# First attention of a two-block decoder kernel: next step's scores and selects moved into the present step, with work shifted between engines

### Which function is being tuned?

```python
x = x + tanh(g_xattn[0]) * _L0_xattn_ref(_layernorm(x), ctx, ctx)      # the change acts here
x = x + tanh(g_ffn[0])   * _L0_ffn_ref(_layernorm(x), ...)             # router, 8 experts, shared expert
x = x + tanh(g_xattn[1]) * _L1_xattn_ref(_layernorm(x), ctx, lens, ...)
x = x + tanh(g_ffn[1])   * _L1_ffn_ref(_layernorm(x), ...)

def _L0_xattn_ref(q, k, v):                 # 16 heads of 16 features
    scores = einsum('bqhd,bkhd->bhqk', qh, kh) / sqrt(16)
    qi = arange(256)[:, None] + (64 - 256)
    causal = arange(64)[None, :] <= qi      # the first 192 queries see no key: all scores equal
    scores = where(causal, scores, -10000.0)
    return einsum('bhqk,bkhd->bqhd', softmax(scores), vh)

def _L1_xattn_ref(...):                     # its image keys and values come from ctx as well
    k_img = rms_norm(ctx_img @ w_k_img.T + b_k_img, g_k_img)
    v_img = ctx_img @ w_v_img.T + b_v_img
```

### What was edited?

The steps of the first attention are reordered. Within step i TensorE now makes the queries' transpose and the scores of step i + 1 first, ScalarE evicts them ahead of the exponential of step i, and GpSimd masks them while step i is still under way; the output of step i is computed in step i on TensorE and added to `x` by VectorE one step later. The spread keys `a_kb` have two buffers, so that GpSimd prepares them two steps ahead. The values `v1` are no longer multiplied by a mask on VectorE: they are zeroed once at the start, and ScalarE copies only the heads of each half. The low parts of weight chunks 0 to 3 are all computed by GpSimd, where VectorE had taken chunks 1 and 3. The means go through bank 3, the attended rows through the second half of bank 5. The statistics of the second group of four row tiles are taken before the low parts of the first.

```diff
--- before.py
+++ after.py
@@ -191,7 +191,7 @@
         ra = [r4[0]]
         ctxt = sb("ctxt", [P, 2, NG, 3 * SK], F32, ra)
-        a_kb = sb("a_kb", [P, 2, 2, 256], F32, ra)
+        a_kb = sb("a_kb", [P, 2, 2, 2, 256], F32, ra)
         quad = sb("quad", [P, 4], F32, ra)
         kv_raw = sb("kv_raw", [P, 2, 2, D], F32, ra)
         bkv = sb("bkv", [P, 4, D], F32, ra)
@@ -507,25 +507,73 @@
                     mm = pe.transpose(bank[4][:, f * P:(f + 1) * P], a_xnb[:, f * P:(f + 1) * P], ident)
                 mm.then_inc(done("a_xt_ps"), 1)
-            def keys_values(k):
+            def keys_a(k):
                 if k == 0:
                     pe.wait_ge(done("kv_in"), 32)
-                wait(pe, done("a_tmp"), 2 * (k - 1))
+                wait(pe, done("kn"), k)
                 for kk in range(2):
                     pe.matmul(bank[6][:, 0:D], ctxt[:, kk, k, 0:P], kv_raw[:, 0, kk, :], start=kk == 0, stop=False)
                 pe.matmul(bank[6][:, 0:D], row0, bkv[:, 0, :], start=False, stop=True).then_inc(done("k_ps"), 1)
-                yield
...
-                yield
+            def values_a(k, e):
+                wait(pe, done("v1_set"), 2 * k)
+                for kk in range(2):
+                    pe.matmul(bank[7][:, e * D:(e + 1) * D], ctxt[:, kk, k, e * SK:e * SK + P], kv_raw[:, 1, kk, :],
+                              start=kk == 0, stop=False)
+                pe.matmul(bank[7][:, e * D:(e + 1) * D], row0, bkv[:, 1, :], start=False, stop=True).then_inc(done("v_ps"), 1)
+            def scores_a(k):
+                wait(pe, done("a_qt"), k + 1)
+                wait(pe, done("a_s"), 2 * k)
+                for f in range(2):
+                    for e in range(2):
+                        if f == 0:
+                            wait(pe, done("a_kb"), 2 * k + e + 1)
+                        for r in range(2):
+                            mm = pe.matmul(bank[r][own[e], f * D:(f + 1) * D], a_qt[own[r], f, e * SK:(e + 1) * SK],
+                                           a_kb[own[r], k % 2, e, f, :], start=True, stop=True)
+                            if f == 1 and e == 1:
+                                mm.then_inc(done("a_s_ps"), 1)
+            def p_turn_a(k):
+                wait(pe, done("a_exp"), k + 1)
+                if k > 0:
+                    pe.wait_ge(done("a_xm"), k)
+                    pe.wait_ge(done("a_mc"), 2 * k)
+                for h in range(2):
+                    wait(pe, done("a_pt"), 2 * (k - 1) + h + 1)
+                    for c in range(4):
+                        cc = 4 * h + c
+                        mm = pe.transpose(bank[2 + h][:, c * P:(c + 1) * P], a_s[:, k % 2, cc * P:(cc + 1) * P], ident)
+                    mm.then_inc(done("a_pt_ps"), 1)
+            def pv_a(k):
+                wait(pe, done("v_in"), 16)
+                wait(pe, done("a_pt"), 2 * k + 2)
+                wait(pe, done("a_at"), k)
+                wait(pe, done("a_tmp"), 2 * k)
+                for c in range(8):
...
+                wait(pe, done("preset"), 1)
+                pe.matmul(bank[3][:, :], avg[:], ctxv[:, 2 * k:2 * k + 2, :], start=True, stop=True).then_inc(done("a_m_ps"), 1)
+            def o_turn_a(k):
+                wait(pe, done("a_at"), k + 1)
+                for f in range(2):
+                    mm = pe.transpose(bank[5][:, D + f * P:D + (f + 1) * P], a_at[:, f, :], ident)
+                mm.then_inc(done("a_o_ps"), 1)
...
             pe.wait_ge(done("setup_in"), 32)
             turn_a(0)
-            for i in range(NG + 1):
...
-                if i == NG:
+            scores_a(0)
+            keys_a(0)
+            values_a(0, 0)
+            values_a(0, 1)
+            for i in range(NG):
+                more = i + 1 < NG
+                if more:
+                    turn_a(i + 1)
+                    values_a(i + 1, 0)
+                    scores_a(i + 1)
+                keys_turn(i)
+                if more:
+                    keys_a(i + 1)
+                p_turn_a(i)
+                if more:
+                    values_a(i + 1, 1)
+                else:
                     rows_turn(0, 0, bank[4])
-                elif i > 0:
...
-                    mm.then_inc(done("a_o_ps"), 1)
+                    rows_turn(0, 1, bank[6])
+                pv_a(i)
+                o_turn_a(i)
...
@@ -1070,60 +1081,79 @@
                 wait(act, done("b_lt_ps"), g)
                 act.activation(lgt[:], bk[:, :], ACT.Copy).then_inc(done("b_lgt"), 1)
+            def scores_out(k):
+                for r in range(2):
+                    wait(act, done("a_s_ps"), 2 * k + r + 1)
+                    if r == 0:
+                        wait(act, done("a_pt_ps"), 2 * (k - 1))
+                        wait(act, done("a_sm"), k - 1)
+                    act.activation(a_s[:, k % 2, :].rearrange("p (f r k) -> p f r k", f=2, r=2)[:, :, r, :], halves(bank[r]), ACT.Copy)                       .then_inc(done("a_s"), 1)
...
+            def values_out(k):
+                act.wait_ge(done("v_ps"), 2 * (k + 1))
+                act.wait_ge(done("preset"), 2)
+                for e in range(2):
+                    src = bank[7][own[e], :].rearrange("p (b h s c) -> p b h s c", b=2, s=2, c=HD)[:, :, :, e, :]
+                    dst = v1[own[e], 2 * k:2 * k + 2, :].rearrange("p b (h s c) -> p b h s c", s=2, c=HD)[:, :, :, e, :]
+                    act.activation(dst, src, ACT.Copy).then_inc(done("v1_set"), 1)
...
+            def means_out(k):
+                for e in range(2):
+                    wait(act, done("a_m_ps"), k + 1)
+                    wait(act, done("a_x"), k)
+                    act.activation(a_out[own[1 - e], e, :], bank[3][own[1 - e], e * D:(e + 1) * D], ACT.Copy)                       .then_inc(done("a_mc"), 1)
             q_out(0)
-            for i in range(NG + 1):
...
-                       .then_inc(done("k_sq"), 1)
+            scores_out(0)
+            act.wait_ge(done("gates_in"), 32)
+            act.activation(gates[:], gates[:], ACT.Tanh).then_inc(done("gates"), 1)
+            keys_square(0)
+            values_out(0)
+            act_split0(act, 0)
+            for i in range(NG):
+                more = i + 1 < NG
+                if more:
+                    q_out(i + 1)
+                    scores_out(i + 1)
+                wait(act, done("a_sub"), i + 1)
+                act.activation(a_s[:, i % 2, :], a_s[:, i % 2, :], ACT.Exp, scale=SCALE).then_inc(done("a_exp"), 1)
+                wait(act, done("kt_ps"), i + 1)
+                if i == 0:
+                    act.wait_ge(done("masks"), 2)
+                act.activation(keys_of(i, 0), left(bank[4]).rearrange("p f (b k) -> p f b k", b=2), ACT.Copy,
+                               scale=parity[:, 0:1]).then_inc(done("kt_hi"), 1)
+                if more:
+                    keys_square(i + 1)
+                else:
+                    late()
+                p_out_a(i)
+                if more:
+                    values_out(i + 1)
+                    act_split0(act, i + 1)
                 else:
                     rows_hi(0, 0, bank[4])
-                if i == 0:
...
-                    late()
+                    rows_hi(0, 1, bank[6])
+                wait(act, done("a_pv_ps"), i + 1)
+                wait(act, done("a_o_ps"), i)
+                act.activation(a_at[:], left(bank[5]), ACT.Copy).then_inc(done("a_at"), 1)
+                means_out(i)
             def xt_out(b, bk):
@@ -1435,7 +1465,8 @@
         def _(dve):
             dve.memset(fill[:], 0.0).then_inc(done("fill"), 1)
-            dve.memset(avg[:], 1.0 / SK).then_inc(done("avg_set"), 1)
+            dve.memset(avg[:], 1.0 / SK).then_inc(done("preset"), 1)
+            dve.memset(v1[:], 0.0).then_inc(done("preset"), 1)
             own_count = [0]
@@ -1492,85 +1523,90 @@
             stats_a(0)
             aggr_a(0)
             norm_a(0)
+            def shift_a(k):
+                v = by_head(a_s[:, k % 2, :], NH)
+                dve.wait_ge(done("a_mx"), k + 1)
+                dve.tensor_tensor(v, v, per_head(a_mx[:]), ALU.subtract).then_inc(done("a_sub"), 1)
...
+            def means_in(k):
+                dve.wait_ge(done("gates"), 1)
+                dve.wait_ge(done("a_m_ps"), k + 1)
+                dve.wait_ge(done("a_mc"), 2 * (k + 1))
+                xs = x_sb[:, GT * k:GT * k + 3:2, :]
+                dve.scalar_tensor_tensor(out=xs, in0=bank[3][:, :].rearrange("p (t d) -> p t d", t=2),
+                                         scalar=gates[:, 0:1], in1=xs, op0=ALU.mult, op1=ALU.add).then_inc(done("a_xm"), 1)
+            def attended_in(k):
+                dve.wait_ge(done("a_ri"), k + 1)
+                dve.wait_ge(done("a_o_ps"), k + 1)
+                for e in range(2):
+                    dve.tensor_tensor(a_out[own[e], e, :].rearrange("p (h e) -> p h e", h=NH),
```

(182 more changed lines are left out.)

53 lines of the change are left out of this document (removed).

### What did one profiled run look like?

How to read it: one execution, slowest core, us unless ns; L and a number is a source line. 1 busy time by engine, 2 the same in 40 slices (tenths; PEclk the granted TensorE clock), 3 DMA queues, 4 the chain that set the end, 5 groups by cost and what they waited for, 6 DMA issues and landing times. The chain is left out here.

```text
span 555.5 us, 8310 instructions
## 1 busy us (share of the span) xinstructions
PE 477.5 (86%) x2688; PEld 373.3 (67%) x2688; DVE 298.1 (54%) x658; ACT 235.6 (42%) x473; POOL 182.7 (33%) x216
## 2 busy tenths in 40 slices
PE   0786789789996999999992968899799999999995
PEld 0454558568774777777782756777678878778784
DVE  2578978573341434434331698898944444443342
ACT  0354445232322554554430358988752333323322
POOL 2555213036561444444434646783210000000000
PEclk9999889999997999999996989999899999999998
DMA  7982045622223243343149201200000001000011
GB/s 283 352 271 57 4 105 125 149 66 87 86 79 103 80 147 124 109 135 116 53 95 194 40 2 29 58 2 2 1 0 1 1 1 38 0 28 11 0 39 38
DMA packets 35126, 43.18 MB, mean 78 GB/s; under 512 B 10800, under 2 KB 29104, under 8 KB 34960
## 3 DMA queue, kind: packets, MB, share of 16 engines
q1 hardware_dynamic: 29824, 26.78, 17.0%
q0 software_dynamic: 4560, 13.54, 8.9%
q10 hardware_dynamic: 704, 2.38, 1.2%
HBM read 26.05 MB, written 16.63 MB: 77 GB/s over the span
## 5 line engine op out<-in xcount | busy, mean ns | idle before, releaser
L2049 POOL DMA_INDIRECT rows_y<-y_e,target x39 | 37.5, 962 | 68.1 <-ACT y_e L1259 67.1
L1410 DVE TENSOR_TENSOR h_sb<-s_sb,wide 128x512 f32<-128x512 f32 x32 | 22.0, 688 | 68.6 <-PE wide L400 53.8
L845 PE MATMUL wide<-wx,xe 128*128 x156 | 55.3, 479 | 1.2 <-ACT xe L1246 1.2
L1018 ACT ACTIVATE s_sb<-wide 128x512 f32<-128x512 f32 x32 | 19.1, 598 | 79.9 <-PE wide L400 79.9
L398 PE MATMUL wide<-f_xt,w_hi 128*128 128x512 f32 (+1 forms) x128 | 51.3, 401 | 0.5 <-DVE f_xt L1359 0.5
L400 PE MATMUL wide<-f_xt,w_lo 128*128 128x512 f32 (+1 forms) x128 | 49.9, 390 | 0.0
L399 PE MATMUL wide<-f_xt,w_hi 128*128 128x512 f32 (+1 forms) x128 | 49.8, 389 | 0.0
L2042 POOL DMA_INDIRECT slots_x<-xn,slot x32 | 31.8, 995 | 45.3 <-DVE slot L1746 27.8
L398 PE MATMUL wide<-xt,ws_hi 128*128 128x512 f32 x88 | 37.5, 427 | 2.9 <-DVE s_sb L1673 2.9
L845 PEld LDWEIGHTS wide<-wx,xe 128*128 128x128 f32 x156 | 30.1, 197 | 12.8 <-issue 3.3
L1221 ACT ACTIVATE s_sb<-wide 128x512 f32<-128x512 f32 x24 | 14.3, 597 | 51.5 <-PE wide L400 43.8
(11 more groups left out here) (237 smaller groups left out, 1208.8 us busy)
## 6 DMA issues: line engine op xcount, KB each, us to landing
slots_x<-fill SPq DMA_DIRECT2D x1, 5070.0 KB, 24.2
x_in<-slots_x SPq DMA_DIRECT2D x19, 260.0 KB, 2.8
stage<-in_ffn_w SPq DMA_DIRECT2D x8, 384.0 KB, 3.4
stage<-in_moe_w SPq DMA_DIRECT2D x6, 384.0 KB, 6.8
x_sb<-rows_y POOLq DMA_DIRECT2D x4, 512.0 KB, 9.0
x_sb<-rows_y POOLq DMA_DIRECT2D x2, 768.0 KB, 8.5
wx<-in_moe_w SPq DMA_DIRECT2D x10, 128.0 KB, 2.5
ctxv<-in_ctx_v ACTq DMA_DIRECT2D x1, 1024.0 KB, 7.6
```

Source lines behind the costliest of these rows:

```text
L845: mm = pe.matmul(bank[i % 2][:, 0:GU], xe[:, i % 3, kk * P:(kk + 1) * P], wx[:, bass.ds(at_expert[i] + kk * GU, GU)], start=kk == 0, stop= ...
L1018: act.activation(s_sb[:, c % 2, :], bank[c % 2][:, :], ACT.Silu).then_inc(done(p + "silu"), 1)
L1410: dve.tensor_tensor(h_sb[:, c % 2, :], s_sb[:, c % 2, :], bank[2 + c % 2][:, :], ALU.mult) .then_inc(done(p + "t"), 1)
L2049: pool.indirect_dma_start(out=rows_y, out_offset=bass.IndirectOffsetOnAxis(ap=target[:, i:i + 1], axis=0), in_=y_e[:, i % 4, :], in_offset ...
```

### What were the times without the change?

| | |
|---|---|
| time, median of 3 runs | 557.72 us (556.2 to 557.98) |
| the profiled execution: time, span | 557.22 us, 555.5 us |
| TensorE busy | 477.5 us (86% of the span) |
| VectorE, ScalarE, GpSimd busy | 298.1, 235.6, 182.7 us |

### Faster or slower?

Run time went down by 1.4%.

The changed kernel takes 548.86 us (median of 4 runs, 548.63 to 550.25), the kernel before 556.96 us in the same comparison. The ratio is 0.9862 with a 95% interval of 0.9831 to 0.9893: 7.7 us faster, between 6.0 and 9.4. The span of the profiled execution falls from 555.5 to 547.3 us.

The account below looks back on a forecast made before the run. The first attention was taken as bound by VectorE and each step's round trip through it. 5.5 + 1.8 + 3.7 - 4.0 - 1.8 = 5.2 us gained there; forecast 552.5 us, range 548.0 to 556.8.

Parts of the forecast that it names:

- VectorE is freed of 5.5 us, and that counts in full: First attention: masked eviction of the values (2.8 us) and two weight splits (2.7 us) leave VectorE, gaining 5.5 us.
- 5.5 us of waits vanish: First attention, VectorE: 1.8 of 5.2 us waiting for selects go, and 3.7 us ahead of the addition of the means.
- 4.0 us are given back, because the exponential stands behind the next step's scores in ScalarE's queue: First attention: sums and the keys' second half come later, costing 1.3 us in each of three steps, 4.0 us.
- 1.8 us are given back by the statistics ahead of the low parts: First attention's end: second row group's statistics move ahead of the low parts that release the router, costing 1.8 us.
- What the attention gains reaches the end nearly whole: Behind the first attention TensorE takes over, 14.08 of 15 us busy, so an earlier attention end should carry through nearly whole.
- The way to a slower kernel: First attention: neighbouring steps wait in in-order queues, ScalarE's above all, some 3 us more in three steps; 561 us; slower 0.11.

### Why was the prediction right, and which of its terms were not?

The main cause of the measured 7.7 us (interval 6.0 to 9.4) is the new order of the steps together with the earlier statistics: VectorE's waits for other engines were filled or went away. With the order alone, all work left on the engines where it was and the statistics in their old place, the kernel gained 3.4 us (2.2 to 4.6); with the statistics alone moved in the old kernel it gained 3.0 us (1.5 to 4.3); with both of these and no work moved between engines it gained 5.0 us (3.6 to 6.3). With VectorE's loads alone moved to the other engines in the old order it gained 0.9 us (0.1 to 1.7). Between VectorE's first maximum over the scores (near 21 us) and the router's first reduction (98.76 us before, 92.29 us after), VectorE's idle time fell from 13.50 to 8.66 us, its busy time only from 64.39 to 62.65 us.

The forecast was faster, 552.5 us in 548.0 to 556.8, and 548.86 us lies inside it, near the fast end. It counted 5.2 us gained at the end of the low parts of the first four row tiles, and these did end 5.2 us earlier, at 68.57 instead of 73.77 us. That agreement is chance. The sum has 3.7 us less work for VectorE up to there (5.5 us moved away, 1.8 us of statistics moved in) and 1.5 us less waiting; in the traces, from the first maximum on, VectorE's busy time fell by 0.74 us and its idle time by 4.57 us. The single terms:

- **VectorE is freed of 5.5 us, and that counts in full** (2.8 us of values, 2.7 us of splits): mis-sized. The same move gained 0.9 us in the old order and 2.7 us in the new one (5.0 to 7.7, with overlapping intervals). The splits brought nothing: with two of them back on VectorE the router started 0.5 us earlier (91.80 against 92.29 us) and the time was the same within the intervals. VectorE's busy time between first maximum and router was even 1.69 us lower with them (60.96 against 62.65 us), because instructions of VectorE beside a GpSimd split had taken longer: a difference 2.47 us and 1.23 us without, four row norms 2.87 us and 1.38 us, two query norms 2.37 us and 0.77 us. That GpSimd had room was read from 60 to 75 us; the splits run before that, and what they cost VectorE was not in the sum. The values did bring something in the new order: with them on VectorE as well, the kernel gained 5.0 us instead of 8.6 (6.8 to 10.5). Only 1.6 of these 3.6 us lie ahead of the router (72.40 against 70.77 us), and 0.96 us of that is a wait behind a fall of TensorE's clock; how the rest comes about is open. In the old order VectorE's freed time turned into waiting: its idle time rose from 13.50 to 15.09 us.
- **5.5 us of waits vanish** (1.8 us for the selects, 3.7 us ahead of the means): right. In the trace after, the selects cost 3.1 us instead of 5.2, all in the first step, and the means nothing.
- **4.0 us are given back, because the exponential stands behind the next step's scores in ScalarE's queue**: too large. VectorE waited for the keys' second half 3.3 us in all, in the first step alone, where it had waited 2.4 us over four steps before. In the later steps VectorE came to that instruction without a wait.
- **1.8 us are given back by the statistics ahead of the low parts**: the sign was wrong. They do stand in front of the low parts, but nothing downstream was waiting for those alone: the router needs all four groups. Put back in the changed kernel, they uncovered a wait of 1.27 us for ScalarE's means and one of 1.18 us for GpSimd's reciprocal roots; moved alone in the old kernel they shortened the stretch to the router by 1.96 us.
- **What the attention gains reaches the end nearly whole**: right in kind, and it grew on the way. Low parts 5.2 us, router 6.5 us, span 8.2 us. The first 1.3 us of the growth are 2.1 us won up to the row norms of the second group (statistics done earlier, no round trip to GpSimd) less 0.8 us of a new wait for ScalarE behind them. Of the last 1.7 us, 1.1 us lies between the first expert matmul and the first expert's output (8.6 us in the profile before, 7.5 us after). There the second four expert matmuls took 2.50 us at a clock mostly of 1.2 GHz before and 1.36 us mostly at 2.4 GHz after. In the old kernel with the statistics alone moved this stretch took 7.5 us as well, and in the eight profiles it lies between 7.5 and 8.9 us, so this part of the gain is not shown to belong to the change.
- **The way to a slower kernel**, neighbouring steps waiting for each other in the in-order queues for 3 us more in each step: not seen. Up to the low parts' end VectorE waited 3.1 us for the selects and 3.3 us for the keys, all in the first step.

The Trainium skill, "SBUF — State Buffer", section "SBUF: two separate sides", says that VectorE and GpSimd share one pair of ports as an exclusive lock, which VectorE needs in a two-port mode or, against a GpSimd instruction that reads SBUF, with two SBUF inputs, that whichever starts first holds it for the whole instruction, and that the other blocks fully. The trace agrees nearly: the difference, which has two SBUF inputs and started 0.42 us into a 1.81 us split, ended 1.08 us after the split did, and takes 1.23 us alone. The Trainium skill, "Perfetto Trace Analysis", section "Optimizing Scalar/DVE Operations", says that moving work between these two engines might not help, because they share that port; the kernel with the two splits back, no slower than the changed one, bears this out.

### What carries over to other kernels?

When an engine is busy for most of a stage but waits in every step, split its stretch up to the mark that the next stage needs into busy and idle time: here the idle time gave 4.84 of 6.58 us, and statistics that have to run anyway were worth 2 us of the stretch merely by standing inside a wait. Before moving elementwise work from VectorE to GpSimd, look at what VectorE runs beside it from SBUF; in the new order moving the values to ScalarE paid, moving the splits to GpSimd did not. When the parts of a sum are uncertain, a total that comes out right is no proof of them: the single parts have to be run.

### What did the runs show of the hardware?

GpSimd stretched only some of VectorE's instructions. The difference of two SBUF operands went from 1.23 to 2.47 us, and the row norms, scaled copies within SBUF, from 1.38 to 2.87 us; the additions of the attended rows, two SBUF operands as well, from 0.75 to 1.44 us beside GpSimd's selects. Reductions (1.2 us) and the additions that read the means from PSUM (0.74 us) kept their time throughout the stage.

TensorE's granted clock can fall in the midst of the attention. In the profile of the kernel with the statistics put back, the scores of the last step were computed at a lower clock than in the changed kernel, whose code is the same up to there (first that kernel, then the changed one; both windows begin with the transpose of the queries; after window and length come the busy times of PE, PEld, DVE, ACT and POOL, then clock, DMA share and GB/s):

```profile
46.23:50.54 4.31, 4.31 (x25) 2.33 (x25) 4.23 (x6) 0.38 (x1) 0.00 (x0) 0.60 0.35 97
```

```profile
46.14:49.04 2.90, 2.76 (x25) 1.74 (x25) 2.87 (x4) 0.48 (x2) 0.00 (x0) 1.00 0.49 138
```

The mean granted clock was 0.60 against 1.00, so part of the window ran at 1.2 instead of 2.4 GHz, after TensorE had been busy for 16.83 us of the 21.2 us before, at full clock. The same 25 matmuls took 4.31 instead of 2.76 us, and VectorE stood 2.27 us for what hung on them. This is why that kernel's profile alone overstates what the statistics are worth, and why they were tried by themselves. The clock fell at the same place in the profiles of the two kernels with the new order and the work left on VectorE, with waits of 0.96 and 1.00 us behind it.

The order also moves the falls of the clock. In all three profiles with the old order it was 0.50 from 27 to 29 us, in none of the five with the new order. TensorE had been busy for 0.44 of the 3 us from 23 to 26 us in the kernel before, and for 2.57 us in the changed one (columns as above, first the kernel before):

```profile
23.00:26.00 3.00, 0.44 (x2) 0.20 (x2) 2.97 (x4) 1.41 (x3) 2.17 (x3) 1.00 1.10 339
27.00:29.00 2.00, 2.00 (x14) 1.07 (x7) 1.77 (x5) 0.93 (x3) 0.34 (x1) 0.50 1.09 335
```

```profile
23.00:26.00 3.00, 2.57 (x15) 1.49 (x17) 2.97 (x3) 1.98 (x4) 2.44 (x3) 1.00 1.09 340
27.00:29.00 2.00, 1.62 (x8) 1.12 (x8) 0.00 (x0) 1.99 (x4) 1.22 (x2) 1.00 1.09 335
```

From the first maximum to the router the mean granted clock was 0.91 before and 0.95 after, and TensorE took 60.30 and 57.22 us for nearly the same count of matmuls (421 and 422). How much of the order's 3.4 us comes by way of the clock was not isolated.
